# Causal attention with the values stationary and the division behind the output projection

### What is the reference?

```python
q = x @ wq + bq
k = x @ wk + bk
v = x @ wv + bv
scale = 1.0 / math.sqrt(H)              # H = 64
w = jnp.einsum('bqh,bkh->bqk', q, k) * scale
mask = jnp.triu(jnp.ones((1, seq, seq), dtype=w.dtype), 1) * -100000000000.0
w = w + mask
w = jax.nn.softmax(w, axis=-1)
z = jnp.einsum('bqk,bkh->bqh', w, v)
z = z @ wo + bo
```

### What was edited?

The weighted sum takes the values (128 keys x 64 dimensions) as the stationary operand and streams the turned weights (128 keys x 128 queries), so that its result has the 64 dimensions on the partitions. ScalarE copies it from there straight into the operand of the projection. The turn of the mixed tile, its SBUF tile, and VectorE's multiplication by the inverse are gone; the addition to x multiplies the projection by the inverse of the row sum.

```diff
             def weigh(b, i):
 
                 dve.wait_ge(exp_ready, b * TB + (i + 1))
                 dve.reciprocal(inv[:, i:i + 1], total[:, i:i + 1]).then_inc(inv_ready, 1)
-                dve.wait_ge(inv_ready, b * TB + (i + 1))
-                dve.wait_ge(o_ready, b * TB + (i + 1))
-                dve.tensor_scalar(mixed[:, i % 2, :], ps_o[:, 0:DA], inv[:, i:i + 1], None, ALU.mult)\
-                   .then_inc(mixed_ready, 1)
 
             def add(b, i):
                 dve.wait_ge(x_biased, b * 2 + (1 if i < 4 else 2))
                 dve.wait_ge(add_ready, b * TB + (i + 1))
-                dve.tensor_tensor(xt(b, i), xt(b, i), ps_x[:, 0:D], ALU.add).then_inc(x_done, 1)
+                dve.wait_ge(inv_ready, b * TB + (i + 1))
+                dve.scalar_tensor_tensor(out=xt(b, i), in0=ps_x[:, 0:D], scalar=inv[:, i:i + 1], in1=xt(b, i),
+                                         op0=ALU.mult, op1=ALU.add).then_inc(x_done, 1)
...
             def mixed_half(b, i):
-                act.wait_ge(m_turned, b * TB + (i + 1))
-                act.activation(mixed_t[:, i % 2, :], ps_x[0:DA, P:2 * P], ACT.Copy).then_inc(m_copied, 1)
+                act.wait_ge(o_ready, b * TB + (i + 1))
+                wait(act, add_ready, b * TB + (i - 1))
+                act.activation(mixed_t[:, i % 2, :], ps_o[0:DA, 0:P], ACT.Copy).then_inc(m_copied, 1)
...
-                    pe.wait_ge(mixed_ready, b * TB + i)
+                    wait(pe, m_copied, b * TB + i)
                     for k in range(i + 1):
-                        mm = pe.matmul(ps_o[:, 0:DA], prob_t[:, i % 2, k * P:(k + 1) * P], v[:, k, :],
+                        mm = pe.matmul(ps_o[0:DA, 0:P], v[:, k, :], prob_t[:, i % 2, k * P:(k + 1) * P],
                                        start=(k == 0), stop=(k == i))
                     mm.then_inc(o_ready, 1)
 
-                def turn_mixed(i):
-                    pe.wait_ge(mixed_ready, b * TB + (i + 1))
-                    pe.wait_ge(x_done, b * TB + i)
-                    alone(pe, w["pe_passed"])
-                    pe.transpose(ps_x[0:DA, P:2 * P], mixed[:, i % 2, :], w["ident"][:, :]).then_inc(m_turned, 1)
-
                 def project(i):
                     pe.wait_ge(m_copied, b * TB + (i + 1))
+                    wait(pe, x_done, b * TB + i)
                     pe.matmul(ps_x[:, 0:D], mixed_t[:, i % 2, :], w["wo1"][:, :], start=True, stop=True)\
                       .then_inc(add_ready, 1)
...
                     turn_weights(i)
-                    if i >= 2:
-                        turn_mixed(i - 2)
                     if i >= 1:
                         weigh(i - 1)
                     if i >= 2:
                         project(i - 2)
-                turn_mixed(TB - 2)
                 weigh(TB - 1)
                 project(TB - 2)
-                turn_mixed(TB - 1)
                 project(TB - 1)
```

More of the change, by code:

```diff
@@ L1209, in attend_causal @@
         prob_t = sb("prob_t", [P, 2, N])
-        mixed = sb("mixed", [P, 2, DA])
         mixed_t = sb("mixed_t", [DA, 2, P])
@@ L1221, in attend_causal @@
         exp_ready, p_turned, p_copied = sem("c_exp"), sem("c_p_turned"), sem("c_p_copied")
-        o_ready, inv_ready, mixed_ready = sem("c_out"), sem("c_inverse"), sem("c_mixed")
-        m_turned, m_copied, add_ready, x_done = sem("c_m_turned"), sem("c_m_copied"), sem("c_add"), sem("c_x_done")
+        o_ready, inv_ready = sem("c_out"), sem("c_inverse")
+        m_copied, add_ready, x_done = sem("c_m_copied"), sem("c_add"), sem("c_x_done")
         x_biased = sem("c_x_biased")
```

### Where does the old version spend its time?

The page is one execution under the profiler, slowest core; times in us unless marked ns, Lnnn a source line. Parts: engine busy times, 40 slices in busy tenths (PEclk is TensorE's granted clock), DMA queues, the critical chain, the costliest instruction groups (busy, mean ns, idle before and its releaser), DMA issues. The chain is left out here.

```text
span 2001.9 us, 26596 instructions
## 1 busy us (share of the span) xinstructions
PE 1563.9 (78%) x8451; PEld 555.9 (28%) x8579; DVE 1733.1 (87%) x3742; ACT 1599.4 (80%) x1374; POOL 1501.7 (75%) x1026
## 2 busy tenths in 40 slices
PE   3778787877888878878887888888887687899966
PEld 1122222212222222222222222222221244466655
DVE  5889999998999999989999999999997488755556
ACT  2789999999999999999999999999999211222243
POOL 4899999998999999899999999999997001000010
PEclk7789999999999999999999999999999787877778
DMA  3110000000000000010000000000000000000001
GB/s 87 40 44 13 14 18 13 13 13 29 28 13 14 18 13 13 13 44 13 13 13 17 15 13 13 14 17 13 13 13 7 1 1 0 1 0 1 1 0 43
DMA packets 32491, 33.12 MB, mean 17 GB/s; under 512 B 5657, under 2 KB 23136, under 8 KB 32352
## 3 DMA queue, kind: packets, MB, share of 16 engines
q1 hardware_dynamic: 30117, 30.12, 4.9%
q10 hardware_dynamic: 2235, 1.28, 0.3%
HBM read 22.74 MB, written 8.39 MB: 16 GB/s over the span
## 5 line engine op out<-in xcount | busy, mean ns | idle before, releaser
L905 POOL TENSOR_TENSOR sigma_weights<-grown 128x1024 f32<-128x1024 f32 x480 | 911.8, 1903 | 0.0
L594 DVE TENSOR_SCALAR sigma_weights<-ps_sig 128x512 int32<-128x512 int32 x1024 | 690.3, 674 | 62.0 <-PE ps_sig L431 60.9
L813 ACT ACTIVATE tau_weights<-ps_tau 128x1024 f32<-128x1024 f32 x506 | 706.6, 1396 | 29.4 <-PE ps_tau L443 29.4
L799 ACT ACTIVATE sigma_weights<-sigma_weights,kernel_shape 128x2048 f32<-128x2048 f32 x256 | 608.0, 2375 | 27.6 <-POOL sigma_weights L905 27.6
L603 DVE TENSOR_TENSOR running_max<-ps_sig,running_max 128x512 f32<-128x512 f32 x896 | 604.1, 674 | 0.0
L878 POOL TENSOR_SCALAR grown<-sigma_weights,kernel_shape 128x1024 f32<-128x1024 f32 x480 | 542.6, 1130 | 60.3 <-DVE sigma_weights L594 59.6
L808 ACT ACTIVATE sigma_weights<-sigma_weights 128x2048 f32<-128x2048 f32 x256 | 586.0, 2289 | 0.1
L485 PE MATMUL ps_acc<-tau_weights,v_heads 128*9 128x512 f32 x2048 | 533.8, 600 | 3.8 <-ACT sigma_weights L808 2.2
L485 PE MATMUL ps_acc<-sigma_weights,v_heads 128*9 128x512 f32 x2048 | 536.7, 603 | 0.0
L443 PE MATMUL ps_tau<-q_operand,k_operand 128*128 128x512 bf16 x885 | 278.7, 385 | 217.2 <-ACT tau_weights L813 209.2
L431 PE MATMUL ps_sig<-q_operand,k_operand 96*128 96x512 bf16 x1024 | 402.0, 393 | 57.0 <-DVE running_max L603 33.2
(11 more groups left out here) (172 smaller groups left out, 1444.3 us busy)
## 6 DMA issues: line engine op xcount, KB each, us to landing
q_operand<-q_parts SPq DMA_DIRECT2D x192, 48.0 KB
k_operand<-k_parts SPq DMA_DIRECT2D x63, 144.0 KB
q_parts<-parts SPq DMA_DIRECT2D x24, 128.0 KB, 2.3
k_parts<-parts SPq DMA_DIRECT2D x18, 128.0 KB, 2.3
x_res<-in_L_attn_x SPq DMA_DIRECT2D x8, 256.0 KB, 4.7
q_operand<-max_rows SPq DMA_DIRECT2D x128, 2.0 KB
out<-x_res SPq DMA_DIRECT2D x4, 512.0 KB, 3.2
k_parts<-parts ACTq DMA_DIRECT2D x6, 128.0 KB, 2.7
```

Source lines behind the costliest of these rows:

```text
L594: dve.tensor_scalar(sig[:, g % SIG_RING, cols].bitcast(I32), ps_sig[:, half, :].bitcast(I32), SIGN_OFF, None, ALU.bitwise_and).then_inc(ma ...
L799: act.activation(chunk(c), chunk(c), ACT.Ln, bias=shape[:, CHUNK * c // TB % H, 1:2]).then_inc(ln_done, 1)
L813: act.activation(tau[:, g % TAU_RING, :], (ps_tau, ps_sig)[tau_bank(g)[0]][:, :, :].rearrange("p h q -> p (h q)"), ACT.Exp, scale=float(DH ...
L905: pool.tensor_tensor(sig[:, g % SIG_RING, :], t, t, ALU.mult).then_inc(sq_ready, 1)
```

### How long did it take before?

| | before |
|---|---|
| median of three runs | 2001.14 us |
| profiled execution | 2003.77 us |
| its span | 2001.9 us |
| granted clock of TensorE, mean | 0.938 |
| VectorE busy | 1733.1 us (87%) |
| ScalarE busy | 1599.4 us (80%) |
| TensorE busy | 1563.9 us (78%) |
| GpSimd busy | 1501.7 us (75%) |
| first to last start of the multiplication by the inverse | 1746.0 to 1912.1 us |

### What did the forecast say?

TensorE was taken to set the pace in the causal stage. Three us from the middle of batches, 6.6 from tails and 1 from starts made 11 us in all: 1990 us, range 1983 to 1997.

### What happened to the run time?

About level: a run takes 0.29% less time than it did.

| | before | after |
|---|---|---|
| median of ten runs | 2001.13 us (1999.76 to 2003.96) | 1995.13 us (1993.03 to 2000.05) |
| profiled execution | 2003.77 us | 1994.49 us |
| its span | 2001.9 us | 1992.7 us |
| granted clock of TensorE, mean | 0.938 | 0.941 |

The ratio is 0.9971, with a 95% interval of 0.9961 to 0.9980: the changed kernel is 6.0 us faster. In the profiled executions the difference is 9.2 us, of which 7.7 us lie between the first turns of the causal stage and its last addition; 2.0 us came before it, in code that the change doesn't touch, and 0.5 us were lost behind it. Beside the experiments further down the kernel before took 2001.2 to 2002.4 us; each ratio there is taken against the kernel before as measured beside that run.

What follows compares the result with a forecast made beforehand.

Steps and rivals of the forecast that it cites:

- The tail of a batch: End of each causal-stage batch, at half clock: 1.65 us saved a batch, 6.6 us in four.
- the slot of the turn: TensorE's time for turning the mixed tile, given back: 0.11 us at full clock, about 0.2 at half clock.
- the wait for the addition ahead of it: TensorE's gap between the projection of tile 5 and the next turn; with the turn's slot, 0.7 us go.
- the earlier last projection: In each batch's tail, the last projection needs only the addition that ended before it, so 0.75 us go.
- The middle of a batch: First five tiles of each batch, TensorE working without a gap: 0.6 to 0.9 us saved a batch, three in all.
- the side on which I had seen the danger: Weighted sum hides weight loads less well: some 60 ns on each of 288 passes, 17 us, ending at 2007; slower: 0.05.
- The start of a batch: Start of batches in the causal stage: another 1 us may come from the shorter chain.
- The clock: TensorE's clock across the causal stage: slots reckoned at full clock, the tail at half; no term for a shift.
- The operations beside TensorE: VectorE and ScalarE: 9.1 us of multiplications removed, mostly not counted; copy unchanged, addition with one more operand 0.29 us.

### Why the time came out in the range, and at half the gain

I forecast 1990 us, 11 us of gain; measured were 1995.1 us and 6.0 us. The direction and the place of the gain were right, and the sum was not.

**The tail of a batch: right in its place, somewhat large in size.** I had reckoned 1.65 us a batch, from the slot of the turn, the wait for the addition ahead of it, and the earlier last projection. The last tail takes 7.05 us from the turns of tile 7 to the last addition where it took 8.59, so 1.54; but the old one ends at half clock (its last projection takes 0.79 us, not 0.48, and its last turn 0.39, not 0.27), so that some 1.1 us are left at equal clock, an estimate. With only tiles 6 and 7 of each batch changed, and TensorE's long wait filled with work, the kernel takes 1970.6 us, as with all tiles changed; with only tiles 0 to 5 changed it takes 1983.2, against 1985.0 with none. With that wait filled the gain is made in the last two tiles.

**The middle of a batch: wrong.** I took the 0.11 us between the start of the turn and that of the weighted sum as time given back, 0.6 to 0.9 us over five tiles, and the weighted sum as unchanged. At full clock tiles 1 to 5 take 0.38 us more than before, 11.07 against 10.69. The weighted sum starts as late behind the turns of the weights as it did (0.70 us, 0.71 before), because its first weight load no longer follows the load ahead of it at once: the weight loads stand idle for 7.1 us ahead of the 32 weighted sums where it was 0.3, and for 9.4 us ahead of the projections where it was 5.1. Its passes, which stream 128 columns each, take 1.09 us for eight against 1.00. That was the side on which I had seen the danger, at 60 ns a pass; it came to 11. Tiles 5 to 7 give about as much back (9.93 to 10.25 us against 10.54 in the first three batches), so that the middle is even at equal clock.

**The start of a batch: nothing.** I had added 1 us for a shorter chain there. At full clock it takes 8.1 us from the turns of x to those of tile 0 with the new form and also with the old one in tiles 0 to 5.

**The clock: left out, and the largest term.** The sum took the clock of each place as given: full in the middle, half in the tail. But the change moves it. Before, a stretch of half clock began in three batches where TensorE waits 3.1 us for the exponential of tile 6, and lasted 24 us, over the tail and the next start. After, such a stretch begins in batches 1 and 3 alone and ends after 7 us: behind tile 7 the time to the next batch is 6.5 to 6.8 us instead of 12.8, and the next start 8.1 instead of 10.2. Together the tails and starts gave 26.4 us, of which some 4.4 are the shorter tails themselves and 22 the clock. In exchange a stretch of 24 us at half clock lies over the middle of batches 2 and 4, where four tiles took 19.9 and 20.0 us instead of 11.07, and 17.8 us were lost.

The main cause of the measured 6 us is this: tails shorter by some 1.1 us a batch, and a clock that gave some 22 us in the tails and starts and took most of it back in two new stretches. That the time fell into my range is luck in so far as these two terms, each larger than the whole gain that I forecast, were both missing from the sum and nearly cancel. One redundant matmul of 0.64 us, put where TensorE waits for 0.54 us early in batches 2 to 4, took both new stretches away and brought the changed kernel from 1995.1 to 1978.3 us. With tiles 6 and 7 alone changed, and nothing added, they don't arise either, and the kernel takes 1982.0 us. In that kernel the clock came back 1.4 to 2.2 us into each batch's first weighted sum of the new form and ahead of any wait of the tail, so that the early end of the old stretches goes with the new form of the sum and not with the shorter waits. Why the new form doesn't do the same between 1784 and 1808 us, over the middle of the second batch, is open.

The Trainium skill, in "TensorE: Matmul & The Clock Gate", section "A second HAM failure mode: psum-queue depth-cycling", tells of a kernel in which TensorE idles briefly and often between groups of matmuls and its clock swings between the two levels. The runs agree in part: with an idle time of 0.54 us filled, two stretches at half clock were gone from one kernel, but the same idle time stood at full clock in another kernel, and in batches 1 and 3 of the same one.

**The operations beside TensorE: right in size, small.** The addition with the multiplication in it takes 345 ns, where I had said 290 and the old one took 282. The 9.1 us of multiplications taken off VectorE show as no gain of their own: VectorE waits for 30.0 us before the addition now, where it waited 10.8.

### What carries over to other kernels?

A sum over slots needs the clock at which each slot is run, and a change that moves TensorE's waits or reshapes its passes can move the half-clock stretches over other, denser work; look at the granted clock by windows before and after, and don't trust "busy", which reads 12.00 of 12 us at half clock. Where TensorE waits for another engine at a known place, a redundant matmul with the same result in a bank that it owns anyway is a cheap test, here worth 16 us in the old kernel and 17 to 25 in the new one. And test a change by parts: with the long wait filled, two of the eight tiles carried all of its gain, and made for these alone, with nothing filled, the gain was three times as large (19.9 us against 6.0).

### What did the runs show of the hardware?

- A stretch at 1.2 GHz outlasts its cause: behind a wait of 3.1 us it lasted 24 us in the kernel before, in which TensorE was busy for 5.1 to 6.0 of every 6 us.
- The streams of 128 columns over 64 stationary ones are no faster than those of 64 over 128 in f32: 1.09 against 1.00 us for eight passes at full clock, and 1.97 us for eight at half.
- The addition that also multiplies by a column took 345 ns on VectorE where the plain one took 282, both with one operand in PSUM, 128x128 in f32.
